# Attention units: low parts of x, rotation, x tile turns and row sums put at other places in each engine's order

### What does this kernel compute?

```python
def _L0_attn_ref(x, W_qkv, W_out):        # called with layernorm(x), 16 heads of 64
    qkv = jnp.einsum('bse,ef->bsf', x, W_qkv)
    qkv = qkv.reshape(batch, seq_len, 3, NUM_HEADS, HEAD_DIM)
    q, k, v = (qkv[:, :, 0], qkv[:, :, 1], qkv[:, :, 2])
    q = rotary_embedding(q, seq_len, HEAD_DIM)
    k = rotary_embedding(k, seq_len, HEAD_DIM)
    scores = jnp.einsum('bqhd,bkhd->bhqk', q, k) * scale
    scores = jnp.where(mask, scores, NEG_INF)
    weights = jax.nn.softmax(scores, axis=-1)
    out = jnp.einsum('bhqk,bkhd->bqhd', weights, v)
    ...
```

### Which lines change?

VectorE makes the low part of an x piece in the unit after its high part, behind that unit's row maxima, where it stood at the end of the same unit; the first of the four pieces moves from unit 7 to unit 8 of its group. The rotation of the last quarter of a projection (j = 3) stands behind `part_low` on VectorE, where it stood ahead of it. TensorE turns a half tile of x ahead of `turn`, and VectorE copies it out at the end of the same unit, where it did so in the next unit ahead of `part_low`. The row sums of a batch are turned into the free half of bank O, not into one of the two Z banks; they no longer take a turn among the Z banks.

```diff
--- before.py
+++ after.py
@@ -504,6 +504,8 @@
         s_ofree = rm.sem("ofree")
         s_ost = [rm.sem(f"ost{i}") for i in range(4)]
         s_rst = rm.sem("rst")
+        s_sumT = rm.sem("sumT")
+        s_sums = rm.sem("sums")
         s_wm = rm.sem("wm")
         s_wmhi = rm.sem("wmhi")
         s_wmlo = rm.sem("wmlo")
@@ -586,8 +588,6 @@
 
         def sums_turn(u):
 
-            if u == U + 2:
-                return B - 1
             if GU * G <= u < U and u % (GU * G) == 4:
                 return u // (GU * G) - 1
             return None
@@ -631,9 +631,6 @@
 
         zorder = [("q", 0, j) for j in range(4)] + [("v", 0, j) for j in range(4)]
         for u in range(-4, U + 6):
-            b = sums_turn(u)
-            if b is not None:
-                zorder.append(("s", b, 0))
             if u < U:
                 zorder += [("q", *c) for c in ends(q_steps(u), 4)] + [("v", *c) for c in ends(v_steps(u), 8)]
         zi = {c: z for z, c in enumerate(zorder)}
@@ -643,7 +640,7 @@
 
 
 
-        XSPLIT = (7, 9, 10, 11)
+        XSPLIT = (8, 9, 10, 11)
 
         def splits(u):
 
@@ -724,7 +721,7 @@
                              ot[:, k % 4, :].rearrange("d (a t) -> d a t", a=2)).then_inc(s_ost[k % 4], 16)
 
             def store_sums(b):
-                sp.wait_ge(s_zfree, zi[("s", b, 0)] + 1)
+                sp.wait_ge(s_sums, b + 1)
                 sp.dma_start(dram["rinv"][b * QT:(b + 1) * QT, :, :].rearrange("q a (f p) -> (q a f) p", p=P),
                              rT[:, :]).then_inc(s_rst, 16)
 
@@ -780,15 +777,15 @@
                                  ).then_inc(s_first[j], 16)
 
             for u in range(U + 6):
-                if u >= U and sums_turn(u - 1) is not None:
-                    store_sums(sums_turn(u - 1))
+                if u == U + 3:
+                    store_sums(B - 1)
                 if values_turn(u - 1) is not None:
                     store(values_turn(u - 1))
                 if u in FRONT_IN:
                     load_front(FRONT_IN.index(u))
                 if u % (2 * QT) in (0, QT + 2) and 0 < u < U - QT:
                     stack(u // QT + 1)
-                if u < U and sums_turn(u - 1) is not None:
+                if sums_turn(u - 1) is not None:
                     store_sums(sums_turn(u - 1))
                 if tile_in(u, 0) is not None:
                     fetch_tile(tile_in(u, 0))
@@ -1069,7 +1066,14 @@
                     for lag in range(1, 4):
                         if tile_in(u, 9 + 4 * a + lag) is not None:
                             pe.wait_ge(s_xs, 2 * tile_in(u, 9 + 4 * a + lag) + a + 1)
+                for lag in range(1, 4):
+                    if sums_turn(u - lag) is not None:
+                        pe.wait_ge(s_sums, sums_turn(u - lag) + 1)
                 values(k)
+
+            def turn_sums(b, out):
+                pe.wait_ge(s_exp, GU * G * (b + 1))
+                pe.transpose(out, rsum[:, b % 2, :], ident[:, :]).then_inc(s_sumT, 1)
 
             def fill(u, late):
                 if u >= U:
@@ -1096,18 +1100,19 @@
                     scores(u)
                 if values_turn(u - 1) is not None and values_turn(u - 1) % 2:
                     values_at(u, values_turn(u - 1))
-                b = sums_turn(u)
-                if b is not None:
-                    z_ready(("s", b, 0))
-                    pe.wait_ge(s_exp, GU * G * (b + 1))
-                    pe.transpose(zbank(("s", b, 0))[:, 0:P], rsum[:, b % 2, :], ident[:, :]).then_inc(s_zfull, 1)
+                if u == U + 2:
+                    pe.wait_ge(s_zfree, len(zorder))
+                    turn_sums(B - 1, Z[0][:, 0:P])
                 fill(u, 0)
+                if sums_turn(u) is not None:
+                    pe.wait_ge(s_ofree, values_done(u))
+                    turn_sums(sums_turn(u), O[:, 2 * P:3 * P])
+                for a in range(2):
+                    if tile_in(u, 9 + 4 * a) is not None:
+                        turn_tile(u, tile_in(u, 9 + 4 * a), a)
                 if 2 <= u < U + 2:
                     turn(u - 2)
                 fill(u, 1)
-                for a in range(2):
-                    if tile_in(u, 9 + 4 * a) is not None:
-                        turn_tile(u, tile_in(u, 9 + 4 * a), a)
                 if values_turn(u) is not None and values_turn(u) % 2 == 0:
                     values_at(u, values_turn(u))
 
@@ -1314,10 +1319,11 @@
                                       ALU.subtract).then_inc(s_ptlo, 1)
 
             def sums(b):
-                dve.wait_ge(s_zfull, zi[("s", b, 0)] + 1)
+                dve.wait_ge(s_sumT, b + 1)
                 if b:
                     dve.wait_ge(s_rst, 16 * b)
-                dve.reciprocal(rT[:, :], zbank(("s", b, 0))[:, 0:P]).then_inc(s_zfree, 1)
+                turned = O[:, 2 * P:3 * P] if b + 1 < B else Z[0][:, 0:P]
+                dve.reciprocal(rT[:, :], turned).then_inc(s_sums, 1)
 
             def out_add(k):
                 dve.wait_ge(s_otmp, k + 1)
@@ -1353,21 +1359,27 @@
                     out_add(k)
                 if tile_in(u, 4) is not None:
                     tile_stats(tile_in(u, 4))
-                for a in range(2):
-                    if tile_in(u, 10 + 4 * a) is not None:
-                        tile_out(tile_in(u, 10 + 4 * a), a)
+                if 0 < u < U:
+                    for p in splits(u - 1):
+                        if p[0] == "x":
+                            x_low(p)
                 for i, j in ends(q_steps(u - 1), 4):
-                    rope_mult(i, j)
-                if sums_turn(u) is not None:
-                    sums(sums_turn(u))
+                    if j < 3:
+                        rope_mult(i, j)
+                if u == U + 2:
+                    sums(B - 1)
                 for n, j in ends(v_steps(u - 2), 8):
                     v_low(n, j)
                 if 2 <= u < U + 2:
                     part_low(u - 2)
-                if u < U:
-                    for p in splits(u):
-                        if p[0] == "x":
-                            x_low(p)
+                for i, j in ends(q_steps(u - 1), 4):
+                    if j == 3:
+                        rope_mult(i, j)
+                if sums_turn(u) is not None:
+                    sums(sums_turn(u))
+                for a in range(2):
+                    if tile_in(u, 9 + 4 * a) is not None:
+                        tile_out(tile_in(u, 9 + 4 * a), a)
                 if u in (U + 2, U + 3):
                     front_low(u - U - 2)
 
```

### What did one profiled run look like?

The page is one execution under the profiler, slowest core; times in us unless marked ns, Lnnn a source line. Parts: engine busy times, 40 slices in busy tenths (PEclk is TensorE's granted clock), DMA queues, the critical chain, the costliest instruction groups (busy, mean ns, idle before and its releaser), DMA issues. The chain is left out here.

```text
span 2834.1 us, 51920 instructions
## 1 busy us (share of the span) xinstructions
PE 2644.6 (93%) x16935; PEld 2339.3 (83%) x16935; DVE 1995.9 (70%) x4219; ACT 1617.2 (57%) x3158; POOL 1501.6 (53%) x1680
## 2 busy tenths in 40 slices
PE   7999989999899999899997799999969999999997
PEld 5888878888788888788886677878759999999997
DVE  6677776777777777667776778878856666666665
ACT  3566666666656666666665533333326666666665
POOL 3676745766656766576754334444424444444444
PEclk9999999999999999999999999999979999999999
DMA  5645443535443544444435554445334444444433
GB/s 166 119 109 121 107 122 83 123 101 129 111 105 89 125 105 119 110 99 97 97 85 142 127 167 142 146 140 152 115 131 99 102 75 88 104 104 104 98 58 52
DMA packets 192360, 316.56 MB, mean 112 GB/s; under 512 B 60496, under 2 KB 106224, under 8 KB 189104
## 3 DMA queue, kind: packets, MB, share of 16 engines
q1 hardware_dynamic: 148656, 216.86, 31.3%
q0 software_dynamic: 43520, 97.46, 13.9%
HBM read 241.08 MB, written 75.17 MB: 112 GB/s over the span
## 5 line engine op out<-in xcount | busy, mean ns | idle before, releaser
L1166 ACT ACTIVATE a_pt<-a_PT 128x512 fp32r<-128x512 f32 (+3 forms) x768 | 350.2, 490 | 455.2 <-PE a_PT L1033 449.1
L1311 DVE TENSOR_TENSOR a_pt<-a_PT,a_pt 128x512 fp32r<-128x512 f32 (+3 forms) x768 | 401.4, 550 | 158.4 <-ACT a_pt L1166 154.2
L1301 DVE CUSTOM_DVE_ANT_0 a_S<-a_S,a_mask 128x1024 f32<-128x1024 f32 (+7 forms) x512 | 387.4, 757 | 76.2 <-PE a_S L1022 74.7
L1155 ACT ACTIVATE a_pb<-a_S,a_nmax 128x1024 f32<-128x1024 f32 (+7 forms) x512 | 380.5, 743 | 36.4 <-DVE a_nmax L1301 36.2
L1033 PE MATMUL a_PT<-early_ident,a_pb 128*128 128x128 f32 x2304 | 346.2, 277 | 53.1 <-DVE a_pt L1311 52.6
L1033 PEld LDWEIGHTS a_PT<-early_ident,a_pb 128*128 128x128 f32 x2304 | 277.2, 142 | 114.4 <-issue 60.6
L1050 PE MATMUL a_O<-a_pt,a_v 128*128 128x256 f32 (+1 forms) x2560 | 345.3, 282 | 17.5 <-DVE a_xt L1286 16.0
L1050 PEld LDWEIGHTS a_O<-a_pt,a_v 128*128 128x128 f32 x2560 | 329.4, 193 | 31.0 <-DVE a_xt L1286 24.0
L1021 PE MATMUL a_S<-a_kh,a_qs 128*128 128x512 f32 (+3 forms) x768 | 285.8, 372 | 15.9 <-DMA a_kl<-early_rot 14.3
L2203 POOL DMA_INDIRECT early_stage<-in_we,e_ix x119 | 128.8, 1082 | 275.3 <-issue 140.5
L1022 PE MATMUL a_S<-a_kl,a_qs 128*128 128x512 f32 (+3 forms) x768 | 258.2, 348 | 0.0
(11 more groups left out here) (329 smaller groups left out, 7579.2 us busy)
## 6 DMA issues: line engine op xcount, KB each, us to landing
a_qs<-early_rot SPq DMA_DIRECT2D x256, 128.0 KB, 2.3
a_kh<-early_rot SPq DMA_DIRECT2D x256, 128.0 KB, 2.4
a_kl<-early_rot SPq DMA_DIRECT2D x256, 128.0 KB, 2.3
m_hn<-scr_hs SPq DMA_DIRECT2D x40, 516.0 KB, 3.7
scr_attT<-a_ot SPq DMA_DIRECT2D x256, 64.0 KB, 2.2
early_stage<-in_wqk POOLq DMA_DIRECT2D x31, 512.0 KB, 4.0
m_att<-scr_attT SPq DMA_DIRECT2D x30, 512.0 KB, 4.4
m_rb<-scr_rinv SPq DMA_DIRECT2D x60, 256.0 KB, 5.2
```

What stands on the lines that cost most here:

```text
L1155: act.activation(pb[u % 2][:, 0:cols], S[u % 2][:, 0:cols], ACT.Exp, bias=nmax[:, u % GU:u % GU + 1], scale=-1.0, accum_out=rsum[:, b % 2, ...
L1166: act.activation(pt[u % 2][:, 0, 4 * s:4 * s + m, (qt % 2) * P:(qt % 2 + 1) * P], PT[(k + s) % 2][:, 0:m * P].rearrange("p (k q) -> p k q" ...
L1301: dve.tensor_tensor_reduce(out=sc, in0=sc, in1=mask[:, T - cols:T], scale=-1.0, scalar=-MASKED, op0=ALU.add, op1=ALU.min, accum_out=nmax[: ...
L1311: dve.tensor_tensor(pt[u % 2][:, 1, 4 * s:4 * s + m, q], PT[(k + s) % 2][:, 0:m * P].rearrange("p (k q) -> p k q", k=m), pt[u % 2][:, 0, 4 ...
```

### How fast was the old version?

| | before |
|---|---|
| time, median of 3 | 2835.35 us |
| the profiled execution | 2835.77 us, its span 2834.1 us |
| mean granted TensorE clock | 0.973 of full speed |
| TensorE busy | 2644.6 us, 93% |
| VectorE busy | 1995.9 us, 70% |
| ScalarE busy | 1617.2 us, 57% |
| GpSimd busy | 1501.6 us, 53% |
| attention units | from about 60 to 1530 us of the span |

### What did the forecast say?

The prediction took TensorE to bound the kernel in attention, busy 339.14 of 355 us between batch turns. Gains of 15, 10 and 2 us summed to 27 us, or 2808 us, put at 2810 us, range 2798 to 2827 us.

### Did it help?

About level: a run takes 0.27% less time than it did.

| | before | after |
|---|---|---|
| time, median of 7 runs of each, us | 2835.35 (2829.65 to 2835.91) | 2825.23 (2821.95 to 2832.68) |
| the profiled execution, us | 2835.77, span 2834.1 | 2824.66, span 2822.9 |
| mean granted TensorE clock | 0.973 | 0.975 |
| TensorE busy, us | 2644.6 | 2640.8 |
| VectorE busy, us | 1995.9 | 2004.1 |

The kernel is 10 us faster by the medians. The ratio after to before is 0.9973 (95% interval 0.9962 to 0.9984), so the gain is real and less than half of the 25 us that were forecast. The time lies inside the forecast range of 2798 to 2827 us, close to its slow end. VectorE is 8 us busier, although its list has as many instructions.

A forecast was written before the change was run, and what follows sets the result against it.

The forecast's parts named there:

- the rotation's move: VectorE's last-quarter rotation: concerns 31 places whose waits are small outside the batch turns; 2 us gain counted.
- The tiles: TensorE's values wait 16.0 us in 23 places for the turned x tile's copy; 10 us counted as gain.
- The feared waits of TensorE in the tile turns: Slower case: early tile turns wait for VectorE or GpSimd, 0.6 us in 48 halves, 29 us; about 2850 us; slower, chance 0.07.
- The x pieces: Batch turns: low parts behind row maxima bring back 5 of 9 us at each of three turns, 15 us.
- The high part was ready: First x piece at a batch turn: VectorE's 0.92 us wait should vanish behind the row maxima, without holding them up.
- the 2.28 us of the first low part: VectorE at a batch turn: time on the first x piece's low part, ahead of row maxima, while TensorE waits.
- The row sums: Row sums turned into bank O: turned only four times, so nothing was counted.

### Why was the prediction wrong?

The prediction summed three gains: 15 us at the three batch turns (x pieces' low parts behind the row maxima), 10 us from the values' wait for the turned x tiles, and 2 us from the rotation, with nothing for the row sums. It gave 2810 us. The direction was right, and 2825.23 us lies inside its range of 2798 to 2827 us; the size was not right, 10 us of gain where 25 were forecast.

**The main cause: the rotation's move, counted as a gain of 2 us, costs 14 us.** With that rotation alone put back in front of the low parts of turned rows the kernel took 2811.19 us, against 2825.23 us for the change as made. The prediction looked at the rotation as work that stands before other work on VectorE, whose waits are small. It is also what GpSimd waits for: GpSimd idled 4.88 us for it, and then had the rotation's sums, the low part of a weight load, the norm of an x tile and the rotation's low part in a row without a gap, followed by 7.8 us of issues of the transfers that bring queries and keys of the next heads. TensorE wanted them just as they landed. The rotation came half a microsecond later, which made the whole row later in all eight groups that have the norm of a tile in it, and in four of them the last transfer then also landed 1.1 to 1.9 us later after its issue than elsewhere. TensorE's waits for this load, without one long wait near the end that every kernel has, went from 4.9 to 11.2 us; with the rotation put back they are 1.8 us. That it is this row, and not VectorE's order, was shown by keeping the rotation late and cutting 2.2 us out of GpSimd's row in nine groups: the waits fell to 1.1 us besides the one that every kernel has, and the kernel took 2810.3 us. The aim of the move was missed too: waits for turned rows were 55.2 us with it and 54.4 us without. Moved alone, on the kernel before, the rotation cost 5.2 us (2840.19 against 2835.0 us).

The waits for the load explain 9.4 of the 12 us between the traces with and without the move. The same 9182 matmuls between unit 0 and unit 496 also kept TensorE busy 2.6 us less (1376.14 in place of 1378.76 us). Why the last transfer landed later in those four groups, 3.3 us in place of 1.8 at one of them, stays open. In each of the four a packet of 16 KB of the profile's "instruction" queue began 0.7 to 1.5 us after the last issue, but with the rotation put back such packets at 1.3 to 1.5 us delayed nothing, so that this is a suspect only.

**The tiles: right in size.** 10 us were forecast from turning the x tiles ahead of the softmax rows. That move alone made the kernel 11.2 us faster (2824.94 against 2836.13 us), and the values' wait for the copy fell from 16.0 to 5.3 us. The way there was not the forecast one in full: over the same units the waits for turned rows took 5.3 of these 10.7 us back, and 2.1 us less wait for the load of queries and keys, 0.6 us less for the Z banks and 1.7 us less busy time of the same matmuls made up for it. The feared waits of TensorE in the tile turns did not come.

**The x pieces: right in the mechanism, too large in size.** 5 us of each turn were to come back. With the rotation in its old place, the kernel with all other parts won 3.0 us more in each of the three turns than the kernel with the tile move alone (for the first turn 6.26 - 3.45 = 2.8 us against 4.16 - 4.32 = -0.2 us). That is 9 us, not 15: 5.0 us of idle time, and 4.0 us less busy time for the same matmuls. As the change was made, the turns won only 5.8 us against the kernel before. The high part was ready for three of the four pieces, as forecast; the first still waited 1.21 us for it. But VectorE's low parts of the first two pieces took 3.54 and 2.60 us, not 1.2 us, because they came to lie beside GpSimd's works on the same memory. With these works cut to 8 columns they took 1.2 us and the turns won 11.8 us. The prediction had one sign of this in its rows, the 2.28 us of the first low part; the trace has 1.23 us for each of the other three, of the same shape. It took the 2.28 us as it was and never asked what else ran then.

The Trainium skill, SBUF — State Buffer, Who interferes with whom, states the rule: VectorE and GpSimd share a port pair, contention for it is an exclusive lock, and a `tensor_tensor` with both inputs in SBUF contends with GpSimd's reads. By that rule, the traces agree: 3.54 us less GpSimd's 2.38 us leaves 1.16 us, and GpSimd's 8 columns took 1.21 us beside VectorE and 0.20 us alone.

**The row sums: counted as nothing, worth some microseconds.** With the rotation in its old place, the kernel with all other parts won 1.5, 3.2 and 1.5 us more than the kernel with the tiles alone in the 16 units in which the sums of a batch are turned (units 128, 256 and 384 on), about 6 us in all. The waits of the projections for the rotation to free a Z bank were 17.3 us with the tiles moved alone, 18.2 us with the rotation moved alone, and 11.3 us with everything but the x pieces moved. The row sums are the only part that this one has besides. Against that stand 2.0 us of new waits of the values for the row sums' copy out of bank O, so some 4 us of the 6 are seen in waits. This is by elimination; the row sums were not moved alone.

By the medians, then, the tiles gave 11.2 us, x pieces and row sums together 13.8 us (2824.94 - 2811.19), and the rotation took 14.0 us back. Without the rotation's move the kernel gained 24.9 us, almost the 25 us that were forecast for all of it. That agreement is partly luck: the x pieces gave 9 us where 15 were counted, and the row sums, counted as nothing, filled most of the gap.

### What carries over to other kernels?

Before a piece of work is moved behind another on its own engine, ask who waits for its result, and follow that row to its end through other engines and transfers. Where an engine idles for it and then works without a gap up to a load that lands just in time, even half a microsecond of delay can be waited for, and again in each group. Duration is a hint too: an instruction that takes twice as long as its equals in the same trace, as the 2.28 us beside 1.23 us here, may have run beside something, and a move can make that better or worse.

### What did the runs show of the hardware?

A VectorE subtraction with both inputs in SBUF (128 x 1024, 1.20 to 1.23 us alone) and a GpSimd subtraction on SBUF did not run side by side: one was stretched by about the time that the other took. It was seen both ways. VectorE took 3.54 us beside 2.38 us of GpSimd, and GpSimd took 1.21 us for 8 columns that take 0.20 us alone. In both cases VectorE's record begins 0.05 to 0.08 us before GpSimd's, at all three turns, so the order of starts that close did not tell which one waited. Where GpSimd had begun 0.4 us earlier (with the rotation put back) VectorE waited, 3.09 us; where VectorE had begun 0.57 us earlier (the second piece in the kernel before) GpSimd waited, 1.80 us for a work whose twin behind it took 1.28 us. VectorE's row maxima, which have one of their two inputs in PSUM, took 1.22 us at 573.29 beside GpSimd's sums at 573.46, and 1.23 us with GpSimd idle (units 96, 112 and 128).

The twelve issues of SyncE that bring one group's queries and keys took 7.55 to 8.42 us in the eight groups of the changed kernel, and the last of them landed 1.8 to 2.2 us after its issue in four of these groups but 2.9 to 3.7 us after it in the other four. So a row that ends in a transfer varies by more than the half microsecond that the change moved it.

TensorE's busy time for the same 9182 matmuls was 1385.10 us in the kernel before and 1376.14 us with the rotation put back, at a granted clock of 0.98 and 0.99 over that stretch. So 9.0 of the 25.1 us between these two traces were shorter busy time and not idle time.
